# Second attention: the negated score maxima ride in spare rows of the stacked queries, brought there by DMA

## The chip, the cores and the metric

The kernel runs on one core of a Trainium2 chip. The metric is the device time of one execution in microseconds (us); three runs of the kernel before gave 334.95, 336.86 and 334.90 us, so a median of 334.95.

## The reference, cut to what matters

Two layers work on x, 4 sequences of 256 tokens of width 128. Each layer adds an attention over x or a 64-token context and a mixture of experts. The part that the change touches is the causal self-attention in the second layer's attention block (`a = _mha(..., masked=True)` below): 16 heads of 8 numbers, 256 queries by 256 keys, for 4 sequences.

```python
def _mha(xk, xv, xq, Wk, Wv, Wq, Wo, bo, masked):
    K = jnp.einsum('bse,hed->bhsd', xk, Wk)
    V = jnp.einsum('bse,hed->bhsd', xv, Wv)
    Q = jnp.einsum('bqe,hed->bhqd', xq, Wq)
    scores = jnp.einsum('bhqd,bhkd->bhqk', Q, K)
    sk = xk.shape[1]
    if masked:
        causal = jnp.triu(jnp.ones((xq.shape[1], sk), dtype=bool), k=1)
        scores = jnp.where(causal, -jnp.inf, scores)
    att = jax.nn.softmax(scores / jnp.sqrt(jnp.asarray(sk, scores.dtype)), axis=-1)
    out = jnp.einsum('bhqk,bhkd->bhqd', att, V)
    out = out.transpose(0, 2, 1, 3).reshape(out.shape[0], out.shape[2], -1)
    return jax.nn.relu(out @ Wo + bo)

x = x + _L0_xattn_ref(_layernorm(x), ctx_1024, ctx_1024, ...)
x = x + _L0_ffn_ref(_layernorm(x), ...)
# inside _L1_xattn_ref:
a = _mha(inputs, inputs, inputs, Wk1, Wv1, Wq1, Wo1, bo1, masked=True)
a = _layernorm(inputs + a, g1, b1)
c = _mha(context_seq, context_seq, a, Wk2, Wv2, Wq2, Wo2, bo2, masked=False)
x = x + _L1_xattn_ref(_layernorm(x), ctx_1024, ...)
x = x + _L1_ffn_ref(_layernorm(x), ...)
```

## The kernel before, in words

The four sequences are called batches 0 to 3; batches 0 and 1 are group 0, batches 2 and 3 group 1. Everything runs in one pass over a hand-made list of steps: `steps` states which step needs which, `parts` gives each step's stages (an engine and an assumed duration each), and `schedule` is a list planner that walks a model clock and writes, for PE, ACT, DVE and POOL, one fixed order of stages. Among the steps that can start it takes the most urgent one: `urgency` adds the longest path still behind a step, minus `GROUP_LEAD` times its group, plus a bonus from the table `PRESSING`. The planner also hands out six of the eight PSUM banks (128 x 512 numbers each); the other two collect sums, one for each group. At run time every engine obeys its order, and semaphores make it wait for what it needs. SP, which issues the DMAs, has an order of its own, written by hand in the block `@block.sync`.

Attention number 1 (`a == 1` in the code) is the causal one. Queries and keys are split into f16 high and low parts and stacked: a head takes a slot of 32 partitions, of which 24 hold the three products high by high, low by high and high by low, and the last 8 are zero. Four heads stand on the 128 partitions, and four such quads side by side make up the 16 heads: `QS` holds the queries (partitions x group x quad x tokens), `kbs` the keys of one batch, laid out so that a head's block is zero in the other heads' slots. For each batch there are these steps:

- `kblocks`: DVE copies the stacked keys into `kbs` (L1341, four copies, one for each slot of 32 partitions).
- `max`, units 0 to 11: PE makes scores with queries on the partitions (L921 or L925, the causal mask on top by L928), and DVE takes the largest for each head (L1400) into `MX`.
- `negmax`: DVE negates the maxima and splits them into a bf16 high and low part (L1407, L1408, tile `MP`), PE transposes them (L936), and ACT copies them out of PSUM to `MT` (L1175). A row of `MT` belongs to a head, a column to a query.
- `scores`, units 0 to 15, one for each head: PE makes the scores with keys on the partitions. L961 and L962 multiply keys by queries (256 and 128 columns: the causal half is left out), L963 and L964 add the negated maximum of the head, by a product of `MT` with a column of `headsel` that selects the head's high and low rows, and L966 adds the causal mask twice. ACT then takes the exponential twice, once to f16 (L1185) and once in f32 (L1188).
- `plow` (even units, DVE) or `plow_pool` (odd units, POOL): the low part of the exponentials, by one subtraction (L667).
- `pv`: PE multiplies by the values (nine small products at L808 to L810), and `out_norm` (L1420, L1422 on DVE) divides at the end of a batch.

An even unit holds its bank until DVE's `plow` has read it, an odd unit until ACT is done. There are three buffers of exponentials (`NPV`), so ACT's unit n waits for `pv` of unit n - 3. The lines that order a unit's start are these, on PE:

```python
                    if u == 0:
                        pe.wait_ge(negT_ready, nth[("negmax", a, b)])
                        pe.wait_ge(masks1_ready if a == 1 else masks0_ready, 1)
```

The first attention (`a == 0`) and the third (`a == 2`) run over the context with keys of their own (`KBX`) and add their maxima by a product with `pairsel` (L954).

Where the planner foresees PE waiting, `keep_running` puts products of constants into the gap (L819), whose results nothing reads.

## Time and profile before

| what | value |
|---|---|
| median of 3 runs | 334.95 us |
| the profiled execution's own time | 333.4 us |
| span of its instructions | 331.1 us |
| PE, DVE, ACT, POOL busy | 288.2, 258.6, 209.3, 153.0 us |
| causal attention, from the first `scores` to the last `pv` | about 126 to 199 us |

The span runs from the first to the last instruction; the execution's own time is 2.3 us longer. Busy time counts an instruction from start to end. Matmuls are pipelined, so two that overlap count once, and the distance between two starts says what one costs in a stream. A row of a timeline names the start, the duration, the engine, the line, the operation, the output and inputs with their shapes, and in brackets how long the engine sat idle before it and what ended that.

### The profile page before, as it was taken

Reading aid. Unit: us, or ns where it says so; the run is one execution under the profiler, and the core shown is the slowest. Engines: PE = TensorE matmul, PEld = TensorE weight load, DVE = VectorE, ACT = ScalarE, POOL = GpSimd, SP = SyncE. Lnnn points to the kernel's source line nnn. Section 1 sums busy time; section 2 is a strip of 40 time slices with the busy share of each in tenths; the row PEclk is TensorE's granted clock in tenths of the full one; section 3 lists DMA queues with packets and bytes.
Section 4 is the critical chain, followed back from the end, with each engine's and each line's share of the span. In section 5 each row is a group of like instructions: output and inputs, shape, how many; then the busy total and the mean of one; then the engine's idle time right before and its main releaser. Section 6 shows DMA issues by size and latency. Waiting matters only on the chain.

```text
span 331.1 us, 8921 instructions
## 1 busy us (share of the span) xinstructions
PE 288.2 (87%) x3475; PEld 221.1 (67%) x3475; DVE 258.6 (78%) x694; ACT 209.3 (63%) x442; POOL 153.0 (46%) x157
## 2 busy tenths in 40 slices
PE   5688858799999898989998998774989999999994
PEld 5555747646666645877776786543755999759993
DVE  3699977887575797979999487789699996893932
ACT  3675973446577658878868999235863658745561
POOL 9901899647542111345434354214423576432451
PEclk9999975779999999999999999799799999999998
DMA  7700323432500000000000000000004002040211
GB/s 239 270 2 1 98 79 114 132 108 67 213 0 2 0 0 4 2 2 2 2 2 3 2 2 3 2 0 2 1 3 163 31 2 98 2 190 2 101 33 33
DMA packets 6609, 16.64 MB, mean 50 GB/s; under 512 B 676, under 2 KB 2984, under 8 KB 6568
## 3 DMA queue, kind: packets, MB, share of 16 engines
q1 hardware_dynamic: 6568, 16.08, 14.1%
q8 instruction: 28, 0.46, 0.6%
q14 instruction: 13, 0.11, 0.1%
HBM read 10.83 MB, written 0.52 MB: 34 GB/s over the span
## 4 chain that ended last, share of the span: by engine, by line
PE 53%; DVE 30%; ACT 5%; issue 5%; POOL 4%; DMA 1%; SPq 0%; DVEq 0%; ACTq 0%
PE ps L808 8%; PE ps L810 7%; PE ps L809 7%; DVE MX L1400 6%; PE ps L1037 5%; DVE prl L667 3%; POOL prl L667 2%; DVE stat L1355 2%; PE ps L881 2%; PE ps L869 2%; PE ps L1129 2%; PE ps L870 2%; PE ps L1025 2%; PE ps L1099 2%; DVE pr L1576 2%
## 5 line engine op out<-in xcount | busy, mean ns | idle before, releaser
L667 POOL TENSOR_TENSOR prl<-pr,prh 128x384 f16<-128x384 f32 (+1 forms) x48 | 49.4, 1030 | 74.0 <-ACT pr L1188 74.0
L1185 ACT ACTIVATE prh<-ps 128x384 f16<-128x384 f32 (+1 forms) x96 | 51.2, 534 | 15.9 <-PE ps L966 6.0
L1400 DVE TENSOR_REDUCE MX<-ps 128x8 f32<-128x512 f32 (+2 forms) x80 | 52.0, 682 | 7.2 <-PE ps L911 4.5
L672 POOL TENSOR_TENSOR prl<-pr,prh 128x512 f16<-128x512 f32 x28 | 32.7, 1171 | 43.6 <-ACT prh L1225 43.6
L777 POOL TENSOR_TENSOR wl<-wraw,wh 128x512 f16<-128x512 f32 (+1 forms) x30 | 34.2, 1161 | 14.2 <-DVE wh L1288 14.2
L667 DVE TENSOR_TENSOR prl<-ps,prh 128x384 f16<-128x384 f32 (+1 forms) x48 | 28.6, 595 | 6.1 <-ACT ps L1188 5.7
L1576 DVE TENSOR_TENSOR pr<-ps,hr 128x512 f32<-128x512 f32 x28 | 19.0, 686 | 11.9 <-ACT hr L1219 10.7
L819 PE MATMUL ps<-cst 128*128 128x128 f32 x120 | 22.8, 331 | 4.7 <-DMA cst<-in_const 4.1
L1188 ACT ACTIVATE ps<-ps 128x384 f32<-128x384 f32 (+1 forms) x48 | 25.8, 538 | 0.0
L1188 ACT ACTIVATE pr<-ps 128x384 f32<-128x384 f32 (+1 forms) x48 | 25.6, 533 | 0.0
L1219 ACT ACTIVATE hr<-ps 128x512 f32<-128x512 f32 x28 | 16.5, 596 | 13.6 <-PE ps L810 12.8
L1225 ACT CAST prh<-pr 128x512 f16<-128x512 f32 x28 | 17.1, 620 | 12.5 <-DVE pr L1576 12.4
L819 PEld LDWEIGHTS ps<-cst 128*128 128x128 f32 x120 | 19.8, 237 | 6.8 <-DMA cst<-in_const 4.1
L808 PE MATMUL ps<-VSh,prh 128*128 128x9 f16 x192 | 20.3, 169 | 1.1 <-DVE prl L667 0.5
L808 PE MATMUL ps<-VBXh,prh 128*128 128x18 f16 x128 | 12.5, 174 | 9.6 <-POOL prl L667 6.8
L808 PEld LDWEIGHTS ps<-VSh,prh 128*128 128x128 f16 x192 | 16.5, 96 | 6.7 <-DVE prl L667 2.3
L810 PE MATMUL ps<-VSh,prl 128*128 128x9 f16 x192 | 19.9, 167 | 0.0
L809 PE MATMUL ps<-VSl,prh 128*128 128x9 f16 x192 | 19.9, 167 | 0.0
L808 PE MATMUL ps<-xs,wh 128*128 128x128 f16 x112 | 19.4, 219 | 0.0
L810 PE MATMUL ps<-xs,wl 128*128 128x128 f16 x112 | 19.4, 219 | 0.0
L809 PE MATMUL ps<-xs,wh 128*128 128x128 f16 x112 | 19.4, 219 | 0.0
L808 PEld LDWEIGHTS ps<-VBXh,prh 128*128 128x128 f16 x128 | 10.5, 98 | 12.9 <-POOL prl L667 8.7
(256 smaller groups left out, 1044.3 us busy)
## 6 DMA issues: line engine op xcount, KB each, us to landing
wraw<-in_weights SPq DMA_DIRECT2D x8, 768.0 KB, 4.1
wraw<-wh SPq DMA_DIRECT2D x6, 384.0 KB, 2.6
wraw<-wl SPq DMA_DIRECT2D x6, 384.0 KB, 3.0
wraw<-in_weights SPq DMA_DIRECT2D x2, 576.0 KB, 7.2
rowb<-in_rows SPq DMA_DIRECT2D x1, 708.0 KB, 4.8
wd<-in_down SPq DMA_DIRECT2D x1, 576.0 KB, 7.2
X<-in_x SPq DMA_DIRECT2D x2, 256.0 KB, 4.3
picks<-in_spread SPq DMA_DIRECT2D x1, 512.0 KB, 5.2
```

The lines of the kernel that those rows point to most:

```text
L667: return engine.tensor_tensor(prl[:, g, three, 0:width], whole, prh[:, g, three, 0:width], ALU.subtract)
L672: return engine.tensor_tensor(hlo[:, g, k % NPV, :], hh[:, g, k % 2, :], hhi[:, g, k % NPV, :], ALU.subtract)
L777: nc.gpsimd.tensor_tensor(wl[:, cols], wraw[:, i % 2, first:end], wh[:, cols], ALU.subtract).then_inc(w_ready, 1)
L808: nc.tensor.matmul(o, a[0], b[0], start=start, stop=False, **kw)
L809: nc.tensor.matmul(o, a[0], b[1], start=False, stop=False, **kw)
L810: return nc.tensor.matmul(o, a[1], b[0], start=False, stop=stop, **kw)
L819: nc.tensor.matmul(ps[b][:, 0:P], ident, consts("tri_q", P), start=True, stop=True)
L1185: nc.scalar.activation(high, src[:, 0:width], ACT.Exp, scale=SCALE[a]).then_inc(pr_ready, 1)
L1188: nc.scalar.activation(whole, src[:, 0:width], ACT.Exp, scale=SCALE[a]).then_inc(prh_ready, 1)
L1225: nc.scalar.copy(hhi[:, g, k % NPV, :], hh[:, g, k % 2, :]).then_inc(hi1_ready, 1)
L1400: nc.vector.tensor_reduce(o, src[:].rearrange("p (h k) -> p h k", h=heads), AX_X, ALU.max).then_inc(max_read, 1)
L1576: nc.vector.tensor_tensor(hh[:, g, k % 2, :], src[:], hr[:, g, k % 2, :], ALU.mult).then_inc(hid_ready[1], 1)
```

## The change

The eight spare rows of each slot now carry the maxima. ACT's copy of the stacked keys `k1` becomes an activation that adds a bias: in quad j, rows 2j and 2j + 1 of each slot's last eight get the constant 1024 (new columns `unit` of the constants). `MX` and `MP` change their layout so that the negated maxima, divided by 1024, come out of the transposition with a head's high and low part in two of the spare rows of its slot. ACT copies them to a new f16 tile `MTQ`, and four DMAs for each batch, one for each slot of eight partitions, bring them from `MTQ` to the spare rows of `QS`, each into all four quads. The key rows of 1024 pick a quad's own pair, so the product L961 of before (L976 now) yields score minus maximum by itself. The two selecting products of each unit, and `headsel`, go.

PE's unit 0 of a batch now waits until all four DMAs of that batch have landed, where it waited for ACT's copy. SP issues the DMAs after the last piece of weights, in the order in which ACT makes the copies, and each group of four waits for its copy; behind them on SP stand the DMA of `slots` and those of the spilled experts' weights.

The planner learns of this: `parts` gives the PE stage of a causal `scores` 0.3 in place of 0.46, the new `LANDS = 2.6` is added between a causal `negmax` and the steps behind it, `GROUP_LEAD` goes from 3.8 to 2.0, and 17 of the bonuses in `PRESSING` have new values (`stack` 173 to 573, `gate1` 767 to 233, `negmax` 1540 to 1465 and so on). So the order of all engines changes, mainly inside the causal attention.

```diff
-GROUP_LEAD = 3.8
+GROUP_LEAD = 2.0
...
+LANDS = 2.6
+UNIT = 1024.0
...
-        return [("pe", .46), ("act", .9 if e[1] == 1 else 1.12)]
+        return [("pe", .3 if e[1] == 1 else .46), ("act", .9 if e[1] == 1 else 1.12)]
...
-                    can[x] = max(can[x], can[e])
+                    can[x] = max(can[x], can[e] + (LANDS if e[:2] == ("negmax", 1) else 0.0))
...
+            for e in orders["act"]:
+                if e[:2] == ("negmax", 1):
+                    b = e[2]
+                    q0 = (b % 2) * S
+                    sp.wait_ge(negT_ready, nth[e])
+                    for h in range(4):
+                        pp = slice(SLOT * h + 3 * D, SLOT * (h + 1))
+                        sp.dma_start(QS[pp, b // 2, :, q0:q0 + S],
+                                     MTQ[pp, b, :].unsqueeze(1).broadcast_to([D, QUADS, S])).then_inc(in_rows[b], 16)
             sp.wait_ge(vctx_mm, nth[("vctx", 2)])
...
-                        pe.wait_ge(negT_ready, nth[("negmax", a, b)])
+                        if a == 1:
+                            pe.wait_ge(in_rows[b], 64)
+                        else:
+                            pe.wait_ge(negT_ready, nth[("negmax", a, b)])
...
-                        nc.tensor.matmul(o[:, 0:S], headsel[:, u:u + 1].broadcast_to([P, P]), mt, **kw)
-                        nc.tensor.matmul(o[:, S:S + P], headsel[:, u:u + 1].broadcast_to([P, P]), mt[:, P:S], **kw)
...
-                    nc.scalar.copy(headsel[:], consts("heads", H))
...
-                    nc.scalar.copy(stacked(*e[1:]), src[:]).then_inc(stack_ready, 1)
+                    if e[1] == "k1":
+                        nc.scalar.activation(stacked(*e[1:]), src[:], ACT.Identity,
+                                             bias=consts("unit", QUADS)[:, e[3]:e[3] + 1]).then_inc(stack_ready, 1)
+                    else:
+                        nc.scalar.copy(stacked(*e[1:]), src[:]).then_inc(stack_ready, 1)
...
-                    nc.scalar.copy(MT[:, e[2], :], src[:, 0:S]).then_inc(negT_ready, 1)
+                    nc.scalar.copy((MTQ if e[1] == 1 else MT)[:, e[2], :], src[:, 0:S]).then_inc(negT_ready, 1)
...
-                        o, heads = MX[:, b, 0, 4 * u:4 * u + 4], 4
+                        o, heads = MX[:, b, 0].rearrange("p (h j) -> p h j", h=4)[:, :, u], 4
...
-                    link(nc.vector.tensor_scalar(MP[:, b, :, 0:H], MX[:, b], -1.0, None, ALU.mult))
-                    nc.vector.scalar_tensor_tensor(MP[:, b, :, H:2 * H], MX[:, b], -1.0, MP[:, b, :, 0:H], ALU.mult,
-                                                   ALU.subtract).then_inc(neg_ready, 1)
+                    high, low, found, unit = MP[:, b, :, 0:H], MP[:, b, :, H:2 * H], MX[:, b], 1.0
+                    if a == 1:
+                        high, low = [MP[:, b].rearrange("p t (h r) -> p (t h) r", h=4)[:, :, 3 * D + i::2] for i in range(2)]
+                        found, unit = found.rearrange("p t (h j) -> p (t h) j", h=4), UNIT
+                    link(nc.vector.tensor_scalar(high, found, -1.0 / unit, None, ALU.mult))
+                    nc.vector.scalar_tensor_tensor(low, found, -1.0 / unit, high, ALU.mult, ALU.subtract).then_inc(neg_ready, 1)
...
+    r = np.arange(P)[:, None] % SLOT - 3 * D
+    const[:, 518:522] = np.where((r >= 0) & (r // 2 == np.arange(QUADS)), UNIT, 0.0)
```

Three places show what moves. On PE at the start of the causal attention, batch 0's `negmax` (L936), the stacking of group 1's queries (L869, L870) and the first unit of `scores` (L961 to L966) stood so before:

```order
L936 MATMUL ps<-identb,MP 128x128 x2
L869 MATMUL ps<-tH,picks 128x512
L870 MATMUL ps<-tL,picks 128x512
L961 MATMUL ps<-QS,kbs 128x256
L962 MATMUL ps<-QS,kbs 128x128
L963 MATMUL ps<-MT,headsel 128x256
L964 MATMUL ps<-MT,headsel 128x128
L966 MATMUL ps<-trib,identb 128x128 x2
```

In the changed kernel the same place reads as follows; L948 is the transposition, L881 and L882 are the stacking, L831 is filling, and L976 begins the first unit:

```order
L948 MATMUL ps<-identb,MP 128x128 x2
L831 MATMUL ps<-cst 128x128
L881 MATMUL ps<-tH,picks 128x512
L882 MATMUL ps<-tL,picks 128x512
L881 MATMUL ps<-tH,picks 128x512
L882 MATMUL ps<-tL,picks 128x512
L881 MATMUL ps<-tH,picks 128x512
L882 MATMUL ps<-tL,picks 128x512
L881 MATMUL ps<-tH,picks 128x512
L882 MATMUL ps<-tL,picks 128x512
L831 MATMUL ps<-cst 128x128
L976 MATMUL ps<-QS,kbs 128x256
```

All four stackings of group 1's queries now stand between the transposition and the first unit, which used to come after one of them.

The maxima of a batch are found while the batch before it is in its units. On DVE, between batch 2's last reduction and batch 3's first one, the order was: last reduction, negated maxima (MP), the last `plow` of batch 1, the key blocks of batch 3 (`kbs`), the `plow` of batch 2's unit 0, `out_norm` of batch 1, and the first reduction of batch 3.

```order
L1400 TENSOR_REDUCE MX<-ps 128x2
L1407 TENSOR_SCALAR MP<-MX 128x2x16
L1408 SCALAR_TENSOR_TENSOR MP<-MX,MP 128x2x16
L667 TENSOR_TENSOR prl<-ps,prh 128x384
L1341 COPY kbs<-hr 32x4x256 x4
L667 TENSOR_TENSOR prl<-ps,prh 128x384
L1420 RECIPROCAL rec<-ps 128x32
L1422 TENSOR_TENSOR lnx<-ps,rec 128x256
L1400 TENSOR_REDUCE MX<-ps 128x4
```

In the changed kernel, where L1428 and L1429 are the negated maxima, L670 is `plow`, L1440 and L1442 are `out_norm`, L1357 is the key blocks and L1417 the reduction:

```order
L1417 TENSOR_REDUCE MX<-ps 128x2
L1428 TENSOR_SCALAR MP<-MX 128x8x4
L1429 SCALAR_TENSOR_TENSOR MP<-MX,MP 128x8x4
L670 TENSOR_TENSOR prl<-ps,prh 128x384 x2
L1440 RECIPROCAL rec<-ps 128x32
L1442 TENSOR_TENSOR lnx<-ps,rec 128x256
L1357 COPY kbs<-hr 32x4x256 x4
L670 TENSOR_TENSOR prl<-ps,prh 128x384
L1340 TENSOR_TENSOR tL<-ps,tH 128x512
L670 TENSOR_TENSOR prl<-ps,prh 128x384
L1417 TENSOR_REDUCE MX<-ps 128x4
```

Two `plow` of batch 1 now stand behind the negated maxima instead of one, `out_norm` comes before the key blocks, and a `turn` (tL) and a second `plow` of batch 2 stand ahead of batch 3's first reduction.

On ACT, behind the copy of batch 3's negated maxima, there stood the exponentials of two units and then a `turn` (tH), the first of the two units being batch 2's last and the second batch 3's first:

```order
L1175 CAST MT<-ps 128x256
L1185 ACTIVATE prh<-ps 128x384
L1188 ACTIVATE pr<-ps 128x384
L1185 ACTIVATE prh<-ps 128x384
L1188 ACTIVATE ps<-ps 128x384
L1167 CAST tH<-ps 128x512
```

In the changed kernel the copy (to MTQ) is followed by batch 2's units 13 and 14, the `turn` and batch 2's unit 15:

```order
L1191 CAST MTQ<-ps 128x256
L1201 ACTIVATE prh<-ps 128x384
L1204 ACTIVATE pr<-ps 128x384
L1201 ACTIVATE prh<-ps 128x384
L1204 ACTIVATE ps<-ps 128x384
L1183 CAST tH<-ps 128x512
L1201 ACTIVATE prh<-ps 128x384
L1204 ACTIVATE pr<-ps 128x384
```

So batch 3's first unit has moved two units and a `turn` further behind the copy.

## Rows read from the trace of the kernel before

**Rows 1.** The page, part 4: the chain that ended last, by engine.

```profile
PE 53%; DVE 30%; ACT 5%; issue 5%; POOL 4%; DMA 1%; SPq 0%; DVEq 0%; ACTq 0%
```

**Rows 2.** Windows, one for each batch's stretch: busy time by engine, TensorE clock.

```profile
core 0: us, PE busy (x) PEld busy (x) DVE busy (x) ACT busy (x) POOL busy (x), PEclk, DMA share, GB/s
...
126.00:141.50 15.50, 15.50 (x224) 11.94 (x223) 12.49 (x25) 13.18 (x31) 5.48 (x6) 1.00 0.01 2
141.50:160.50 19.00, 17.24 (x303) 13.75 (x301) 16.87 (x31) 15.61 (x40) 8.21 (x9) 1.00 0.01 3
160.50:180.00 19.50, 17.73 (x285) 13.95 (x286) 19.05 (x44) 13.86 (x34) 8.74 (x10) 1.00 0.01 2
180.00:206.50 26.50, 24.97 (x426) 20.36 (x424) 18.35 (x40) 25.46 (x59) 11.69 (x12) 1.00 0.01 2
```

**Rows 3.** Groups by line and shape, 112 to 207 us: busy, mean, idle before.

```profile
L1185 ACT ACTIVATE prh<-ps 128x384 f16<-128x384 f32 x64 | 31.7, 496 | 10.6 <-PE ps L966 6.0 <-PE ps L810 3.4
...
L963 PE MATMUL ps<-MT,headsel 128*128 128x256 bf16 x64 | 17.4, 272 | 0.0
...
L1400 DVE TENSOR_REDUCE MX<-ps 128x4 f32<-128x512 f32 x16 | 10.7, 686 | 2.0 <-PE ps L928 1.9
```

**Rows 4.** Timeline of PE, one unit of scores and the next one's start.

```profile
139.77 0.27 PE L961 MATMUL ps<-QS,kbs 128*128 128x256 f16 x1
...
139.93 0.27 PE L963 MATMUL ps<-MT,headsel 128*128 128x256 bf16 x1
...
140.10 0.28 PE L966 MATMUL ps<-trib,identb 128*128 128x128 bf16 x2
140.21 0.27 PE L961 MATMUL ps<-QS,kbs 128*128 128x256 f16 x1
```

**Rows 5.** Timeline of SP: two DMA issues, one right behind the other.

```profile
0.72 0.46 SPq L693 DMA_DIRECT2D lni<-in_ctx  x1
1.24 0.44 SPq L694 DMA_DIRECT2D cst<-in_const  x1
```

**Rows 6.** Line L726, the two DMAs of the output, 256 KB each.

```profile
DMA to landing us min/median/max: 2.3/2.9/3.4
```

**Rows 7.** Timeline of DVE from 113 to 179 us, where batches begin and end.

```profile
115.31 3.68 DVE L1400 TENSOR_REDUCE MX<-ps 128x4 f32<-128x512 f32 x6
...
128.67 0.69 DVE L1400 TENSOR_REDUCE MX<-ps 128x4 f32<-128x512 f32 x1 [0.24 <-PE ps L928]
...
140.43 0.19 DVE L1408 SCALAR_TENSOR_TENSOR MP<-MX,MP 128x32 bf16<-128x32 f32 x1
...
143.25 0.56 DVE L667 TENSOR_TENSOR prl<-ps,prh 128x384 f16<-128x384 f32 x1 [1.37 <-ACT ps L1188]
143.72 3.09 DVE L1341 COPY kbs<-hr 32x1024 f16<-32x1024 f16 x4
...
148.09 0.69 DVE L1400 TENSOR_REDUCE MX<-ps 128x4 f32<-128x512 f32 x1
...
159.74 0.19 DVE L1408 SCALAR_TENSOR_TENSOR MP<-MX,MP 128x32 bf16<-128x32 f32 x1
...
163.88 0.68 DVE L1400 TENSOR_REDUCE MX<-ps 128x4 f32<-128x512 f32 x1
...
178.67 0.19 DVE L1408 SCALAR_TENSOR_TENSOR MP<-MX,MP 128x32 bf16<-128x32 f32 x1
```

**Rows 8.** Timeline of ACT: first and last copy to MT, and the next units.

```profile
125.40 0.40 ACT L1175 CAST MT<-ps 128x256 bf16<-128x256 f32 x1
...
126.96 0.50 ACT L1185 ACTIVATE prh<-ps 128x384 f16<-128x384 f32 x1
...
127.75 0.49 ACT L1185 ACTIVATE prh<-ps 128x384 f16<-128x384 f32 x1
...
179.27 0.37 ACT L1175 CAST MT<-ps 128x256 bf16<-128x256 f32 x1 [0.76 <-PE ps L936]
...
180.62 0.50 ACT L1185 ACTIVATE prh<-ps 128x384 f16<-128x384 f32 x1
```

More of the change, by code:

```diff
@@ L30 @@
 CONST = {"ident": 0, "tri_q": 128, "tri_k": 256, "signs": 384, "iota": 390, "heads": 398, "experts": 414,
-         "over": 422, "before": 425, "jump": 489, "home": 497, "nth": 505, "part": 508}
-NCONST = 518
+         "over": 422, "before": 425, "jump": 489, "home": 497, "nth": 505, "part": 508, "unit": 518}
+NCONST = 522
 ROUTED, SPILL = 7, 3
@@ L591, in build @@
         neg_mm, negT_ready = sem("neg_mm"), sem("negT_ready")
+        in_rows = [sem(f"in_rows{b}") for b in range(B)]
         sc_mm, pr_ready, prh_ready, pv_done = sem("sc_mm"), sem("pr_ready"), sem("prh_ready"), sem("pv_done")
```

9 lines of the change are left out of this document (5 added, 4 removed).

## The prediction

> **What bounds the kernel now.** I read the chain of waits first: PE holds 53% of the path that ends last, DVE 30%, ACT 5% [rows 1]. That is a mean over the span, so I went on to windows, one for each batch of the causal attention [rows 2]. The TensorE clock is granted in full in all four (1.00). In the first window PE is busy for 15.50 of 15.50 us and DVE for 12.49. In the second PE has 17.24 of 19.00 and DVE 16.87. In the third DVE leads with 19.05 of 19.50, ahead of PE's 17.73. In the last ACT does: 25.46 of 26.50, with DVE at 18.35. So the change takes work from an engine that is the limit in one window of four, beside DVE in another, and not the limit in the last two. The groups by line say the same: of the 10.6 us that ACT waits ahead of its 64 first exponentials 6.0 are for PE's last score product, and the batches' first reductions on DVE wait 1.9 us for PE [rows 3].
>
> **What is removed.** In a unit of `scores` the next unit's first product starts 0.44 us after this one's, and from the first selecting product to the mask product it is 140.10 - 139.93 = 0.17 us [rows 4]. The two products that go are therefore worth 0.17 us of PE's stream, not the 272 ns that one alone shows [rows 3], which overlaps its neighbours. 64 units make 64 x 0.17 = 10.9 us. They shorten the run only where something waits for PE.
>
> **What is added: a road of four DMAs.** Batch 0's copy ended at 125.80 and ACT began its first unit at 126.96 [rows 8]. Now four DMAs stand between them. SP issues one every 0.52 us (from 0.72 to 1.24) [rows 5], so the fourth leaves 1.55 us after the first. No DMA of 16 KB stands alone in this trace. The nearest are the output's, 256 KB, which landed 2.3 to 3.4 us after their issue [rows 6]; I take 2.0 for a sixteenth of the bytes, below the lower one. That makes 3.55 us from copy to rows. The ends are 2.3 (the four issues cost nothing) and 1.55 + 3.4 = 4.95.
>
> The Trainium skill (DMA: Bandwidth & Descriptors, section on the anatomy of one DMA) gives a fixed 2.0 us for each DMA, almost whatever its size, and warns that small transfers are all fixed cost. With it a landing is 2.0 + 0.04 us, the road 3.6 and the forecast 0.2 us higher. The output's 2.3 us at the low end agrees; no row here shows a small one.
>
> **The sum, from batch to batch.** DVE sets the pace between a batch's first reduction and its negated maxima, so I follow these marks [rows 7] and move them. A reduction takes 3.68 / 6 = 0.61 us, a `plow` 143.72 - 143.25 = 0.47, both from start to start [rows 7]; a unit takes ACT 127.75 - 126.96 = 0.79 [rows 8]; the two instructions of MP some 0.4.
>
> Start. Rows of batch 0 land at 125.80 + 3.55 = 129.35, ACT starts at 129.65 instead of 126.96. The four stackings that the planner put into the gap hide PE's share of that, not DVE's: batch 1's first reduction came 1.71 us after ACT's start (128.67). Now unit 0's `plow` and `pv` stand ahead of its product, so I add 0.45: 131.8, that is 3.1 late.
>
> Batch 1's loop. On DVE 12 reductions and 4 `plow` stand between the marks (5 before): 12 x 0.61 + 4 x 0.47 + 0.4 = 9.6 us, 0.1 more for a unit that is awaited, against 140.62 - 128.67 = 11.95. Of the 2.2 us that this is shorter, 0.47 is the `plow` that has moved behind MP and the rest is waiting for PE that goes. MP ends at 141.5: 0.9 late.
>
> First handover. Before, 148.09 - 140.62 = 7.5 us passed to the next first reduction, 3.09 of them the key blocks. Now: 1.3 to the end of the copy (0.8 as at batch 3 [rows 7, 8], and 0.5 more, as it stands behind unit 12 on ACT), 3.55 of road, 0.3 on PE, 0.8 of exponentials, and the 1.3 us that passed before between the key blocks' end at 146.81 and the reduction (`plow` and `out_norm`). That is 7.25; the key blocks run meanwhile. First reduction at 148.75: 0.65 late.
>
> Batch 2's loop. 12 reductions, 5 `plow` (6 before) and MP: 10.1 us instead of 159.93 - 148.09 = 11.8. MP ends at 158.85, 1.1 early. Here PE's relief has won all that it can, since the sum has no idle time left in it.
>
> Second handover. Before, only 163.88 - 159.93 = 3.95 us, because batch 2's units followed the copy at once. Now 1.35 to the copy's end, 3.55 of road, 0.3 on PE; then the order of DVE asks for unit 2's `plow` and a `turn` ahead of the reduction, which ACT delivers after three units and a copy of twice MT's columns (3 x 0.79 and an estimate of 0.5 from MT's 0.40 [rows 8], 2.9 us), and 0.47 for the `plow`: 8.55. First reduction at 167.4: 3.5 late.
>
> Batch 3's loop. 178.86 - 163.88 = 15.0 us before, without a gap; two `plow` and a `turn` (on DVE one pass as long as a reduction, so an estimate of 0.6) have left it: 13.45. MP ends at 180.85: 2.0 late.
>
> Last handover. The copy ends 0.8 us after MP, as before (179.64 against 178.86): 181.65. The rows land at 185.2, the first unit starts at 185.5 instead of 180.62: 4.9 late. Units 13 to 15 and a `turn` lie under the road (3 x 0.79 + 0.5 = 2.9 of 3.55 us), and of these the `turn` used to come later: 0.5 off, 4.4.
>
> Last window. ACT is full there; its 26.50 - 25.46 = 1.04 us of idle time are all that can be given back. So 3.4 us late, and the chains of both groups behind it (third attention, experts) pass that on.
>
> Costed at nothing: ACT's bias on eight stackings (an activation instead of a copy, both one pass over 128 x 512; an estimate of 0.1 us each way for each, or 0.8 in all, in the stretch before 126 us and beside PE's and DVE's work); the strided layouts of MX and MP (reductions with 2, 4 or 8 results for each partition have like times; an estimate of 0.1 us for each batch either way); four fillers more on PE, which stand in waits; SP's later DMAs, which wait until batch 3's copy and are read only in the expert layer behind the attentions. Outside the causal attention the order moves too (the third attention's key blocks come earlier, the last experts' `down` and `back` change places). Work stays the same there, and I take 0, with 1 us either way.
>
> The sum is made against the profiled execution's 333.4 us: 333.4 + 3.4 = 336.8. The median of the runs shown is 334.95, so for a median I say 334.95 + 3.4 = 338.3.
>
> **The rivals.** Faster: PE's relief reaches ACT. If ACT, not DVE, is last in the loops, the 6.0 us that it waits for the score product [rows 3] go, and the road hides under the units that ACT still has to do behind each copy (two or three, 1.6 to 2.4 us, with a `turn`). Only the start stays, 129.65 - 126.96 = 2.7 us. 2.7 - 6.0 = -3.3: 331.6. It decides if a batch's rows land before ACT has run out of units. For it: PE's 53% of the chain and the full first window. Against it: DVE's 19.05 of 19.50 and ACT's 25.46 of 26.50, which no product of PE shortens [rows 2]. 15%.
>
> No change: the four issues overlap, or the landing is quicker than the output's. With a road of 2.3 us each of four handovers is 1.25 shorter, 5.0 in all. Two of these run out of slack (in the second handover `out_norm` and the key blocks then come last, in the last one ACT's own units), so I count 3.1: 3.4 - 3.1 = +0.3, 335.3. Against it: the issues stood 0.52 us apart though SP waited for nothing [rows 5]. 27%. The Trainium skill, on the same page and section, puts the sequencer's dispatch of one DMA at some 50 ns, and by that rule the road would be 2.2 us and the time near this rival's 335.3; the 0.52 us of [rows 5] speak against it.
>
> Much slower: each DMA lands like the output's slower one. 3.4 for 2.0 us makes the road 4.95, and 4 x 1.4 = 5.6 us more: 343.9. For it: 32 short runs for each DMA, on 8 partitions only. Against it: the other DMA of the output took 2.3 [rows 6]. 10%.
>
> **How the numbers follow.** My forecast has 48%: 338.3, by itself from 335.5 to 341.5 (a road 0.7 us shorter or longer, at four places). The range for 8 in 10 reaches to the faster rival and most of the way to the slowest: 332.0 to 343.0. A measurement of this kernel tells about 1% from no change, 3.35 us, and the forecast lies on that edge. Half of it (0.24), the slowest rival (0.10) and the larger share of what lies between them make 0.42 for slower. The no-change rival and the other half, less a little, make 0.44. For faster 0.14, nearly all of the faster rival.
>
> **What would show it.** Right: the issues on SP stand about 0.5 us apart, four at a time; 3.3 to 3.8 us from the end of a copy to MTQ to the first product of the batch; DVE idle for 2 us or more in the second handover; a stretch of PE between copy and unit 0 in which it waits for a DMA; windows of batches 1 and 2 no longer than before, the two after these longer. Wrong: a road below 2.8 us, PE waiting at no unit 0, or batch 3's first unit before 182 us on the trace. The relief is judged apart: DVE's waits for PE's products in the loops should be gone.

## The result, and the profile after

The changed kernel takes 349.08 us (median of 10 runs) beside 335.87 us of the kernel before on the same chip: a ratio of 1.0417, 95% interval 1.0363 to 1.0472. The forecast was 338.3 us and the range ended at 343.0. A ratio, here and in the table of experiments, compares only executions in the faster of two states into which they fall, so it is not the quotient of the medians, and for e1 to e4 and e13 to e15 it rests on four such executions of the kernel before. The profiled execution has a span of 346.8 us, 15.7 more than before. Of these 15.3 lie between the end of ACT's copy for batch 0 and the end of its copy for the third attention's first batch (84.61 us, 69.27 before).

First the windows of that stretch, cut at the marks which the prediction moved: copy of batch 0, first reduction of batch 1, its negated maxima, first reduction of batch 2, and so on.

```profile
core 0: us, PE busy (x) PEld busy (x) DVE busy (x) ACT busy (x) POOL busy (x), PEclk, DMA share, GB/s
125.07:133.59 8.52, 6.15 (x46) 4.23 (x47) 2.01 (x5) 5.13 (x12) 0.91 (x1) 0.80 0.06 12
133.59:143.27 9.68, 9.28 (x143) 6.63 (x141) 9.61 (x19) 6.59 (x17) 3.66 (x4) 1.00 0.01 2
143.27:152.94 9.67, 6.15 (x86) 4.69 (x83) 5.21 (x12) 6.27 (x16) 3.65 (x4) 0.69 0.05 8
152.94:163.75 10.81, 10.52 (x174) 7.60 (x172) 10.40 (x20) 8.71 (x22) 4.57 (x5) 0.96 0.01 2
163.75:175.79 12.04, 6.43 (x96) 5.34 (x93) 5.11 (x12) 5.82 (x16) 2.73 (x3) 0.72 0.04 7
175.79:189.38 13.59, 11.80 (x150) 7.17 (x147) 13.11 (x32) 7.76 (x19) 6.04 (x7) 1.00 0.01 2
189.38:209.68 20.30, 16.17 (x244) 11.99 (x245) 10.56 (x23) 15.88 (x39) 6.57 (x8) 0.83 0.08 21
```

Read the first column after the window (its length), then the engines, then the clock. Rows 2, 4 and 6 are DVE's loops: DVE is busy for nearly all of them, as the prediction said. Rows 1, 3 and 5 are the handovers: no engine is busy for more than three quarters, and the granted clock, 1.00 in all of [rows 2], is 0.80, 0.69 and 0.72. The last row, ACT's window, has 0.83.

The road itself is in the chain of waits; here for batches 0 and 2. Columns: start, duration, what. The piece between the third issue and PE's product is the fourth DMA, from its issue to its landing.

```profile
125.09 0.82 SPq L719
125.95 0.72 SPq L719
126.72 0.68 SPq L719
127.44 2.03 DMA QS<-MTQ
129.51 0.28 PE ps L976
...
165.30 0.68 SPq L719
166.02 0.67 SPq L719
166.74 0.68 SPq L719
167.46 3.74 DMA QS<-MTQ
171.25 0.39 PE ps L976
```

Three issues in a row take 2.35 us (125.09 to 127.44) where 1.55 was taken from [rows 5]; the landing takes 2.03, and 2.0 was taken. From the end of the copy the roads are 4.4, 4.2, 5.9 and 4.2 us. Only batch 2's landing here was 3.74.

DVE's marks, which answer to [rows 7]: first reductions of batches 1, 2 and 3, and the ends of their negated maxima.

```profile
133.59 0.69 DVE L1417 TENSOR_REDUCE MX<-ps 128x4 f32<-128x512 f32 x1 [2.13 <-PE ps L940]
...
143.07 0.20 DVE L1429 SCALAR_TENSOR_TENSOR MP<-MX,MP 128x32 bf16<-128x32 f32 x1
...
152.94 0.69 DVE L1417 TENSOR_REDUCE MX<-ps 128x4 f32<-128x512 f32 x1 [0.59 <-PE ps L940]
...
163.55 0.20 DVE L1429 SCALAR_TENSOR_TENSOR MP<-MX,MP 128x32 bf16<-128x32 f32 x1
...
175.79 0.68 DVE L1417 TENSOR_REDUCE MX<-ps 128x4 f32<-128x512 f32 x1
...
189.18 0.20 DVE L1429 SCALAR_TENSOR_TENSOR MP<-MX,MP 128x32 bf16<-128x32 f32 x1
```

The groups by line and shape, which answer to [rows 3]: busy time, mean, idle time before them.

```profile
L1201 ACT ACTIVATE prh<-ps 128x384 f16<-128x384 f32 x64 | 32.0, 500 | 26.2 <-PE ps L979 19.9 <-PE ps L822 6.2
...
L976 PE MATMUL ps<-QS,kbs 128*128 128x256 f16 x64 | 19.9, 311 | 9.9 <-DMA QS<-MTQ 9.6
...
L1417 DVE TENSOR_REDUCE MX<-ps 128x4 f32<-128x512 f32 x16 | 10.2, 682 | 2.8 <-PE ps L940 2.7
```

ACT waits for PE's last score product 19.9 us, where it waited 6.0 [rows 3]. PE waits for the rows for only 9.6 us in all; the rest of the roads lies beside other work of PE. What the clock does to a unit stands in PE's timeline, which answers to [rows 4], first in a handover, at a granted clock of 0.50 (148.96 to 152.94 us), then late in the next one, where the clock has come back:

```profile
150.00 0.42 PE L976 MATMUL ps<-QS,kbs 128*128 128x256 f16 x1
...
150.53 0.42 PE L976 MATMUL ps<-QS,kbs 128*128 128x256 f16 x1
...
174.21 0.29 PE L976 MATMUL ps<-QS,kbs 128*128 128x256 f16 x1
...
174.50 0.27 PE L976 MATMUL ps<-QS,kbs 128*128 128x256 f16 x1
```

A unit without the selecting products takes 174.50 - 174.21 = 0.29 us of PE at the upper level (2.4 GHz), 150.53 - 150.00 = 0.53 at the lower (1.2 GHz), and with them, at the upper level, it had taken 0.44 [rows 4].

### The profile page after: what moved, and what is told of

It reads as the page before. It is cut to its first block, busy times and chain, and to the rows that moved or that the text cites. A ratio compares the mean times of both kernels' runs of the same rounds, so it can differ in the third digit from the quotient of the medians.

```text
span 346.8 us, 8696 instructions
## 1 busy us (share of the span) xinstructions
PE 291.1 (84%) x3355; PEld 219.2 (63%) x3355; DVE 257.9 (74%) x694; ACT 209.4 (60%) x441; POOL 153.5 (44%) x157
## 4 chain that ended last, share of the span: by engine, by line
PE 43%; DVE 27%; ACT 11%; issue 6%; POOL 4%; DMA 4%; SPq 3%; POOLq 0%; DVEq 0%; ACTq 0%
PE ps L820 6%; PE ps L822 5%; DVE MX L1417 5%; PE ps L821 5%; PE ps L1050 5%; ACT prh L1201 3%; DMA QS<-MTQ 3%; SPq L719 2%; PE ps L976 2%; DVE stat L1371 2%; POOL prl L670 2%; PE ps L979 2%; PE ps L831 2%; PE ps L893 2%; DVE pr L1596 2%
## 5 line engine op out<-in xcount | busy, mean ns | idle before, releaser
L670 POOL TENSOR_TENSOR prl<-pr,prh 128x384 f16<-128x384 f32 (+1 forms) x48 | 49.4, 1030 | 90.4 <-ACT pr L1204 90.4
L1201 ACT ACTIVATE prh<-ps 128x384 f16<-128x384 f32 (+1 forms) x96 | 51.6, 538 | 31.6 <-PE ps L979 19.9
L1417 DVE TENSOR_REDUCE MX<-ps 128x8 f32<-128x512 f32 (+2 forms) x80 | 50.8, 682 | 8.2 <-PE ps L923 5.4
L670 DVE TENSOR_TENSOR prl<-ps,prh 128x384 f16<-128x384 f32 (+1 forms) x48 | 28.6, 595 | 17.7 <-ACT ps L1204 17.5
L831 PE MATMUL ps<-cst 128*128 128x128 f32 x128 | 25.2, 339 | 5.7 <-DMA cst<-in_const 4.2
L976 PE MATMUL ps<-QS,kbs 128*128 128x256 f16 x64 | 19.9, 311 | 9.9 <-DMA QS<-MTQ 9.6
L831 PEld LDWEIGHTS ps<-cst 128*128 128x128 f32 x128 | 21.8, 244 | 8.1 <-DMA cst<-in_const 4.2
L820 PEld LDWEIGHTS ps<-VSh,prh 128*128 128x128 f16 x192 | 16.5, 97 | 10.1 <-POOL prl L670 6.1
L820 PE MATMUL ps<-VBXh,prh 128*128 128x18 f16 x128 | 12.7, 174 | 10.1 <-POOL prl L670 7.0
L979 PE MATMUL ps<-trib,identb 128*128 128x128 bf16 x128 | 20.1, 245 | 0.0
L822 PE MATMUL ps<-VSh,prl 128*128 128x9 f16 x192 | 19.9, 167 | 0.0
L821 PE MATMUL ps<-VSl,prh 128*128 128x9 f16 x192 | 19.9, 167 | 0.0
L820 PE MATMUL ps<-xs,wh 128*128 128x128 f16 x112 | 19.3, 219 | 0.0
```

The costliest lines, as they stand in the source:

```text
L670: return engine.tensor_tensor(prl[:, g, three, 0:width], whole, prh[:, g, three, 0:width], ALU.subtract)
L820: nc.tensor.matmul(o, a[0], b[0], start=start, stop=False, **kw)
L821: nc.tensor.matmul(o, a[0], b[1], start=False, stop=False, **kw)
L822: return nc.tensor.matmul(o, a[1], b[0], start=False, stop=stop, **kw)
L831: nc.tensor.matmul(ps[b][:, 0:P], ident, consts("tri_q", P), start=True, stop=True)
L976: nc.tensor.matmul(o[:, 0:S], kb[:, j, h, 0:P], QS[:, g, j, q0:q0 + S], start=True, stop=True)
```

## The experiments

Three things change at once: the products (P), the road (R) and the order (O). Seven of the eight combinations were run. Every kernel without the products also has the bias in ACT's copies and the new layouts of `MX` and `MP`, and e16_padded has these too; no run sets them apart (a copy of one quad takes ACT 0.71 us for 0.63, eight times, ahead of the stretch). The first table has the median of each and its ratio, with the 95% interval, to the kernel before on the same chip.

| kernel | products | road | order | median, us | ratio |
|---|---|---|---|---|---|
| before | kept | no | old | 335.87 | 1 |
| e7_old_order_no_road | gone | no | old | 335.97 | 1.0032 (0.9989 to 1.0074) |
| e3_no_road | gone | no | new | 340.47 | 1.0139 (1.0049 to 1.0228) |
| e1_order_only | kept | no | new | 344.59 | 1.0341 (1.0275 to 1.0408) |
| after | gone | yes | new | 349.08 | 1.0417 (1.0363 to 1.0472) |
| e2_old_order | gone | yes | old | 353.26 | 1.0577 (1.0433 to 1.0720) |
| e16_padded | as many, of constants | yes | new | 355.60 | 1.0611 (1.0527 to 1.0694) |
| e5_two_queues | gone | shorter | new | 345.68 | 1.0311 (1.0233 to 1.0389) |
| e6_keep_pe_paced | gone | PE kept busy | new | 346.38 | 1.0321 (1.0216 to 1.0427) |
| e4_keep_pe | gone | PE kept busy | new | 351.03 | 1.0526 (1.0408 to 1.0645) |
| e9_per_slot | gone | by slot | new | 346.46 | 1.0352 (1.0251 to 1.0453) |
| e10_per_slot_old_order | gone | by slot | old | 348.13 | 1.0374 (1.0299 to 1.0450) |
| e13_max_first | gone | yes | new, maxima ahead | 353.01 | 1.0524 (1.0458 to 1.0591) |
| e14_max_first_per_slot | gone | by slot | new, maxima ahead | 358.80 | 1.0673 (1.0561 to 1.0785) |
| e15_twice | doubled | no | old | 343.84 | 1.0246 (1.0185 to 1.0308) |
| e8_lands | gone | yes | LANDS 4.4 | 359.16 | 1.0742 (1.0645 to 1.0838) |
| e11_table_only | kept | no | table alone | 346.24 | 1.0306 (1.0231 to 1.0382) |
| e12_lands_only | kept | no | LANDS alone | 373.87 | 1.1177 (1.1057 to 1.1298) |

The second has the stages of the causal attention, read off the DVE and ACT timelines of each profile as above (us; the first from the end of batch 0's copy, the last to the end of the copy for the third attention's first batch). "Predicted" is the prediction's own marks; in the last stage it is 16.21 of before plus what the lateness still grew by, 3.4 - 2.0. Each other column is one profiled execution; e3's took 342.58 us, where its median is 340.47, and e1's 342.82, where its median is 344.59.

| stage | before | predicted | after | e1 (O) | e3 (P, O) | e7 (P) | e2 (P, R) |
|---|---|---|---|---|---|---|---|
| to the first reduction of batch 1 | 2.87 | 6.0 | 8.52 | 5.50 | 5.00 | 2.47 | 7.98 |
| loop of batch 1 | 11.95 | 9.7 | 9.68 | 9.83 | 9.69 | 12.08 | 12.49 |
| first handover | 7.47 | 7.25 | 9.67 | 8.07 | 7.13 | 6.72 | 9.81 |
| loop of batch 2 | 11.84 | 10.1 | 10.81 | 11.01 | 10.85 | 12.87 | 11.53 |
| second handover | 3.95 | 8.55 | 12.04 | 9.68 | 8.18 | 4.06 | 8.51 |
| loop of batch 3 | 14.98 | 13.45 | 13.59 | 13.87 | 13.75 | 14.60 | 15.58 |
| to the third attention's copy | 16.21 | 17.6 | 20.30 | 18.16 | 18.89 | 16.82 | 20.78 |
| sum | 69.27 | 72.65 | 84.61 | 76.12 | 73.49 | 69.62 | 86.68 |

**The order alone, e1_order_only.** The kernel before with after's planner numbers.

```diff
-GROUP_LEAD = 3.8
+GROUP_LEAD = 2.0
+LANDS = 2.6
-PRESSING = {...}
+PRESSING = {...}
-        return [("pe", .46), ...
+        return [("pe", .3 if e[1] == 1 else .46), ...
```

> The kernel before with the planner's numbers of after (GROUP_LEAD, PRESSING, LANDS, 0.3 for a causal unit): the selecting products are back and no DMA brings rows, but every engine keeps after's order. Theory ROAD (the wait for the rows costs, by its length) and theory CLOCK (the waits also take the granted clock of PE down to 1.2 GHz for a stretch, and slower products cost as much again) both expect no long wait at unit 0, a granted clock near 1.00 from 125 to 195 us and 335 to 339 us. Theory ORDER (the new order, with units 0 of a batch behind more of the rest, is what costs) expects 343 us or more.

3.4% over before. ROAD and CLOCK, as they were stated, both miss: without any DMA the order costs 6.85 us of the stretch: 5.7 in the second handover, 2.6 at the start, 2.0 in the last stage and 0.6 in the first handover, of which the loops give back 4.1. The granted clock is 0.82 in the second handover, though nothing waits for rows there, and 1.00 in the other stages. And its loops are within 0.3 us of after's, with the selecting products in them. The first line is before's first loop, the others are e1's three:

```profile
128.67:140.62 11.95, 11.95 (x182) 9.24 (x181) 10.42 (x19) 10.11 (x24) 4.65 (x6) 1.00 0.01 2
...
132.22:142.05 9.83, 9.68 (x144) 7.24 (x143) 9.76 (x19) 6.85 (x18) 3.65 (x4) 1.00 0.01 2
...
150.12:161.13 11.01, 11.01 (x192) 9.14 (x191) 10.70 (x21) 8.48 (x20) 4.58 (x6) 1.00 0.01 3
...
170.81:184.68 13.87, 12.92 (x176) 8.73 (x173) 13.19 (x31) 7.91 (x20) 5.92 (x7) 1.00 0.01 3
```

So it was the order that shortened the loops, not the products that went. In its first loop PE has 144 products where before has 182: the order has moved units of the batch, with their `plow`, out of the loops into the start (58 products for 25) and the second handover (106 for 65).

**The old order with the road, e2_old_order.** The reverse edit: after with before's numbers.

> The kernel after with the planner's numbers of before: the DMAs and the new products stay, every engine keeps before's order. ROAD and CLOCK expect the four roads of 4.2 us or more to stand open in this order too: 346 to 353 us, granted clock below 0.9 in at least two of the windows from 125 to 195 us. ORDER expects the loss to go: 337 us or less.

5.8% over before, 0.3 us past the upper end of what ROAD and CLOCK expected, with a granted clock of 0.61, 0.83 and 0.55 in the start and the handovers: ORDER falls as the whole cause. It is 1.6% over after, with intervals that overlap a little: with a road the new order is no worse, and probably better.

**No road, e3_no_road.**

```diff
-            for e in orders["act"]: ... sp.dma_start(QS[...], MTQ[...]) ...
-                            pe.wait_ge(in_rows[b], 64)
+                            pe.wait_ge(negT_ready, nth[("negmax", a, b)])
-ACT.Exp, scale=SCALE[a])
+ACT.Exp, scale=SCALE[a] / (64.0 if a == 1 else 1.0))
```

> The kernel after without its sixteen DMAs: unit 0 of a batch waits for ACT's copy, as in before. The maxima are left out of the scores, and the exponential's scale is divided by 64 so that it stays finite; instructions and order are else those of after. ROAD and CLOCK expect the relief of PE alone: 329 to 334 us, granted clock near 1.00. ORDER expects 341 us or more.

340.5, between the two expectations. Against after the road costs 2.8%, some 9.3 us; against e1 the lighter units save 2.0% in this order. The stage table says where the lighter units help: 0.50, 0.94 and 1.50 us in the start and the handovers, where three to six units stand in a row on PE, and only 0.14, 0.16 and 0.12 in the loops; the last stage is 0.73 longer. The granted clock is not near 1.00, as ROAD and CLOCK expected: it is 0.82 and 0.79 in the two handovers and 0.82 in the last stage, with no rows to wait for. So the road alone does not account for the lower clock of after.

**The products alone, e7_old_order_no_road.** The same edit on e2_old_order.

> The kernel after with before's order and without the DMAs (unit 0 waits for ACT's copy; the maxima are left out of the scores, and the exponential's scale is divided by 64): what the removed products alone are worth. If PE's relief reaches the end of a batch: 329 to 333 us beside 335.9 of before. If DVE and ACT hold it back: 334.5 to 338 us.

0.3% above before, with an interval that includes no change: 128 products less on PE are worth nothing measurable there, and against this kernel the road of e2_old_order costs 5.4%. The loops, with DVE and the clock:

```profile
127.39:139.47 12.08, 11.40 (x173) 7.64 (x171) 10.96 (x21) 10.94 (x27) 5.48 (x6) 1.00 0.01 2
...
146.19:159.06 12.87, 11.94 (x184) 8.17 (x184) 11.27 (x22) 10.19 (x26) 5.47 (x6) 0.87 0.01 1
...
163.12:177.72 14.60, 12.59 (x186) 8.67 (x184) 14.43 (x35) 10.60 (x25) 6.87 (x8) 0.99 0.01 2
177.72:194.54 16.82, 15.74 (x230) 11.85 (x231) 10.40 (x23) 14.99 (x37) 6.38 (x7) 0.81 0.01 2
```

and what ACT waits for ahead of its 64 first exponentials:

```profile
L1189 ACT ACTIVATE prh<-ps 128x384 f16<-128x384 f32 x64 | 32.1, 501 | 10.1 <-PE ps L967 5.6 <-PE ps L813 4.0
```

5.6 us for the last score product, 6.0 before. Two windows have a granted clock of 0.87 and 0.81 where before has 1.00, so PE, with less to do, is slower for part of it. By the stage table these two are together 1.6 us longer than in before, and the five at 0.99 or more together 1.3 shorter. So even at the full clock little of the 10.9 us comes through, and the windows of lower clock take that back; no run held the clock to set it apart.

**The products put back under the road, e16_padded.** Two products of constants ahead of L976, overwritten by it.

```diff
+                        sel = identb[:, u:u + 1].broadcast_to([P, P])
+                        nc.tensor.matmul(o[:, 0:S], sel, trib[:].rearrange("p a k -> p (a k)"), start=True, stop=True)
+                        nc.tensor.matmul(o[:, S:S + P], sel, trib[:, 1, :], **kw)
```

> The kernel after with two products of constants in each causal unit, of the shapes of the selecting products that were taken away (they are overwritten, so the output stays). It sets the relief apart under the road. If the shorter units are worth under the road what they are worth in after's order without it (e1_order_only less e3_no_road, 2.0% of before): 353 to 358 us. If PE, kept busier, holds a granted clock that gives the relief back: 346 to 350 us.

355.6: the lighter units are worth 1.9% under the road, as they are without it (2.0%). The road costs 2.7% with the heavier units (e16 against e1) and 2.8% with the lighter ones. So in the new order the parts add up: order +3.4%, road +2.7%, products -1.9%.

**The products made twice, e15_twice.** The kernel before, with a first pair of selecting products ahead of L961.

> The kernel before with each unit's two selecting products made twice (128 more products; the first pair is overwritten): 64 x 0.17 = 10.9 us more of PE's stream. If PE's stream is what ends the loops, as the prediction's relief assumed: 342 to 347 us. If it is not, as e7_old_order_no_road says: 335 to 338 us.

2.5% slower: 8.2 of the 10.9 us added to PE's stream come through (6.2 to 10.3 by the interval). PE's stream is at its limit in places of the old order (busy for all 11.95 us of before's first loop, and for all 13.13 of this kernel's); work added there counts, and work taken away does not. DVE and ACT right behind PE would explain that, and so would the lower clock of e7; no run decides between them. An engine with 53% of the chain [rows 1] does not say what a lighter one would give.

**The road by slot, e9_per_slot and e10_per_slot_old_order.** Units 0 to 3 wait for one DMA each and read their own 32 partitions.

```diff
+                    if a == 1 and u < 4:
+                        pe.wait_ge(in_rows[b][u], 16)
...
+                        own = slice(SLOT * h, SLOT * (h + 1)) if u < 4 else slice(0, P)
+                        nc.tensor.matmul(o[:, 0:S], kb[own, j, h, 0:P], QS[own, g, j, q0:q0 + S], start=True, stop=True)
```

> The kernel after, where units 0 to 3 of a batch each wait only for the DMA of their own slot and multiply only that slot's 32 partitions (a head's keys are zero in the others). The road to unit 0 is then one landing, some 2.1 us, instead of 4.3. In e3_no_road unit 0 started 1.9 to 2.4 us behind the copy without any DMA, since after's order has other work there. So if the road's length is what e3_no_road took away, nearly all of that comes back: 339.5 to 342.5 us. If a landing alone, or the DMAs' presence, costs as well: 344 to 348 us.

> e2_old_order with the same waits by slot: before's order has little work between copy and unit 0, so four landings of 2.1 us stand open: 341 to 345 us beside 336 of e7_old_order_no_road and 353 of e2_old_order. If a wait costs more than its length (a lower granted clock behind it): 346 to 349 us.

In e9 unit 0 starts 2.1 to 2.5 us behind the copy, and PE's wait for the rows at these products is all but gone, 0.7 us in all for 9.6:

```profile
PE ps L977 <- DMA QS<-MTQ: 0.7, 4, 0.2
```

Yet 346.5: not the first expectation, by which the road to unit 0 was what e3_no_road took away, but the second. PE's timeline for batch 0 shows where the gain went.

```profile
128.28 0.28 PE L977 MATMUL ps<-QS,kbs 32*128 32x256 f16 x1 [0.21 <-DMA QS<-MTQ]
129.01 0.28 PE L977 MATMUL ps<-QS,kbs 32*128 32x256 f16 x1 [0.17 <-DMA QS<-MTQ]
129.74 0.28 PE L977 MATMUL ps<-QS,kbs 32*128 32x256 f16 x1 [0.18 <-DMA QS<-MTQ]
130.44 0.28 PE L977 MATMUL ps<-QS,kbs 32*128 32x256 f16 x1 [0.15 <-DMA QS<-MTQ]
...
131.61 0.59 PE L933 MATMUL ps<-kbs,QS 128*128 128x512 f16 x1
```

Unit 0 starts early, but the next batch's first maximum (L933) stands behind six units, and unit 3 still needs the fourth DMA, 4.4 us behind the copy. From unit 0 to the next first reduction it takes 4.4, 4.8 and 6.1 us, where after takes 4.1, 4.0 and 4.5. The two handovers have a clock of 0.64 and 0.68, below after's; whether the products on 32 partitions have a part in that was not tested. In the old order the wait by slot gives 2.0% back, with intervals that just touch and 7.6 us of PE's waits left; at 3.4% or 11 us above e7 it stays in the second expectation, a wait that costs more than its length.

**Two queues, e5_two_queues.** Two of the four DMAs go to ACT's queue, right behind its copy.

```diff
+                    if e[1] == 1:
+                        sc.wait_ge(negT_ready, n)
+                        for h in range(2, 4): ... nc.scalar.dma_start(QS[...], MTQ[...]).then_inc(in_rows[b], 16)
```

> The kernel after, with two of each batch's four DMAs issued by SP and two by ACT, right behind its copy. If the issues on one queue make the road long (0.72 us apart, landing 2.03 us behind the fourth), it falls from 4.3 to some 2.8 us and four roads give back up to 4 x 1.5 = 6 us less what two issues cost on ACT: 343 to 347 us. If the DMAs are served one after the other wherever they are issued: 348 to 351 us.

345.7: inside the first expectation, 1% below after, though the intervals overlap. The road did not fall to the 2.8 us expected: unit 0 starts 3.7 to 4.3 us behind the copy. PE waits for the rows only once (1.7 us, batch 0); in the other batches the `pv` that stands ahead of unit 0 comes late, since ACT's issues, 0.70 to 1.57 us each, hold up the exponentials behind them. In the second batch two held it from 146.46 to 148.15:

```profile
146.46 1.57 ACTq L1198 DMA_DIRECT2D QS<-MTQ  x2
148.15 0.49 ACT L1209 ACTIVATE prh<-ps 128x384 f16<-128x384 f32 x1 [1.71 <-PE ps L822]
```

**Maxima under the road, e13_max_first and e14_max_first_per_slot.** The orders are changed by hand behind the planner.

```diff
+    for b, early in ((0, 6), (1, 3), (2, 2)):
+        moved = [("max", 1, b + 1, u) for u in range(early)]
+        for engine, ahead in (("pe", ("scores", 1, b, 0)), ("dve", ("plow", 1, b, 0))):
+            rest = [e for e in orders[engine] if e not in moved]
+            at = rest.index(ahead)
+            orders[engine] = rest[:at] + moved + rest[at:]
```

> The kernel after with one change of order on PE and DVE: the first 6, 3 and 2 maxima of batches 1, 2 and 3 stand ahead of unit 0 of the batch before, so that they lie under the road instead of behind it. If the road is dear because after's order puts 5 to 6 units, which need the rows, ahead of the next batch's first maximum: first reduction of batch 1 within 1.5 us of the copy (8.5 in after), and 338 to 343 us. If ACT, which has no units to do under a road, is what the road costs: 346 to 350 us.

> e13_max_first with the waits by slot of e9_per_slot. If both shorten the same wait, no more than 1 us below e13_max_first; if the late slots 1 to 3 were what kept e9_per_slot from its gain: 3 us or more below the better of the two, 336 to 341 us.

The first reduction of batch 1 comes 2.3 us behind the copy (8.5 in after), yet the copy of batch 1 ends 20.10 us behind batch 0's, 19.64 in after: the loop has grown from 9.68 to 16.24. What DVE did early it gave back by waiting. ACT's 16 units, and the last maxima that stand between them on PE, set the end, and ACT waits longer for score products than in after (19.9):

```profile
ACT prh L1207 <- PE ps L985: 25.1, 11, 6.6
```

In the next batch the moved maxima hold PE back until the key blocks are done (151.5; unit 0 of batch 1 began at 154.36, 7.3 us behind its copy). So it is slower, 353.0, and slower still with the waits by slot, 358.8, both above every expectation. That DVE stands still under a road is not what makes it dear. That ACT has nothing to do under it would fit these runs, but no run gave ACT work there.

**PE kept busy, e4_keep_pe and e6_keep_pe_paced.** A semaphore for each DMA, and products of constants between the waits for them: 2, 3, 3 and 3, then 0, 2, 2 and 1.

```diff
+                            for h, n_fill in enumerate((0, 2, 2, 1)):
+                                for _ in range(n_fill):
+                                    nc.tensor.matmul(ps[fill][:, 0:P], ident, consts("tri_q", P), start=True, stop=True)
+                                pe.wait_ge(in_rows[b][h], 16)
```

> The kernel after, with PE kept busy while it waits for the rows: a semaphore for each DMA, and 2, 3, 3 and 3 products of constants before the waits for the four landings of a batch (some 0.2 us each at the higher clock). CLOCK expects a granted clock of 0.95 or more in the windows from 125 to 195 us and 341 to 345 us. ROAD alone expects the clock to matter little: 347.5 to 350 us. ORDER expects no change: 348 to 350 us.

> The kernel after with products of constants on PE between the landings of a batch's rows, 0, 2, 2 and 1 of them (0.39 us each), so that they end before the last landing, where e4_keep_pe's 11 ran up to 2.3 us beyond it. CLOCK expects the first reduction 2.6 to 2.9 us behind unit 0's start as in e4_keep_pe (4.0 in after) and, with that, 344 to 346.5 us. ROAD alone expects 348 to 350 us.

e4 is above every expectation. Behind batch 0 its 11 filling products took 2.6 us at a granted clock of 1.00, near the 0.2 us each expected; behind batch 1 they took 4.2, mostly at 0.50, and ran past the landing: unit 0 began 6.6 us behind its copy, 4.25 in after. The handovers have 0.84 and 0.85, not the 0.95 that CLOCK expected. Paced, in e6, the windows of the start and the first handover are

```profile
126.42:133.79 7.37, 6.67 (x56) 4.55 (x57) 2.01 (x6) 4.50 (x11) 0.71 (x1) 1.00 0.06 11
...
143.47:152.41 8.94, 7.10 (x96) 6.07 (x93) 5.12 (x11) 5.99 (x16) 3.25 (x4) 0.81 0.05 9
```

at 1.00 and 0.81 instead of 0.80 and 0.69, and 1.15 and 0.73 us shorter than after's. The second handover (0.70 for 0.72) and the last stage (0.83 for 0.83) keep their clock. In the time this is 346.4, in CLOCK's expectation and 1% below after, again with intervals that overlap. The clock is part of the price, a smaller one than the wait: CLOCK holds as an addition, not as the main cause.

**The planner's numbers, e8_lands, e11_table_only and e12_lands_only.** LANDS at 4.4 in after; PRESSING and GROUP_LEAD of after in before; LANDS and the 0.3 in before.

> The kernel after with LANDS = 4.4 in the planner, the road that the trace shows, instead of 2.6; order alone changes. If the loss comes from a planner that was told too short a road (work that could lie under it stands behind unit 0): 342 to 346 us. If the road is longer than anything that can lie under it: 347 to 352 us.

> The kernel before with after's PRESSING and GROUP_LEAD alone (LANDS and the 0.46 as before, selecting products kept, no DMAs). If the table makes the order that cost 7 us in e1_order_only: 341 to 345 us. If it is LANDS, which has the planner put other work ahead of unit 0: 334 to 338 us.

> The kernel before with LANDS = 2.6 and the 0.3 of a causal unit alone (PRESSING and GROUP_LEAD as before, selecting products kept, no DMAs). If LANDS makes the order that cost 7 us in e1_order_only: 341 to 346 us. If it is the table: 334 to 338 us.

All three are slower than any expectation allowed. The truer landing time made it 3% slower than after, though PE waits for the rows for only 2.7 us in all, 9.6 in after. Of the two halves of the new numbers, the table alone costs 3.1% and LANDS alone 11.8%, together 3.4%: their costs do not add up, and neither half can be blamed by itself. Where the time of these three goes was not followed up.

No version beat the kernel before; the nearest, e7_old_order_no_road, leaves out the maxima.

## Why the prediction was wrong

Its sum for the profiled execution was 3.4 us; the spans differ by 15.7. The stage table splits the difference, and four steps of the sum failed: the spacing of the issues, the stretch from the rows to the next first reduction, the last window, and what the loops owe to the products.

- **The road** was right in kind and too short. The step that failed is "SP issues one every 0.52 us": these DMAs, with 32 short runs each, hold SP for 0.67 to 0.82 us and stand 0.72 to 0.86 apart. Four roads of 4.4, 4.2, 5.9 and 4.2 us instead of 3.55 make 4.6 us: 2.6 of them are the spacing, and 1.7 the one landing of 3.74 us in this execution. The row it was taken from, 0.44 to 0.46 us, was one of several: in the same trace SP's issues took from 0.33 to 0.81 us. The landing of 2.0 us was right (2.03 to 2.07 for seven of the eight in after and e2), but no row gave it: it was set below the output's 2.3, and the first load of that trace, 128 KB and nearer in size, landed in 2.4, so that it hit owes something to luck. The much slower rival had the length nearly right (4.95) for the wrong reason, a slow landing. The Trainium skill (DMA: Bandwidth & Descriptors, section on the anatomy of one DMA, there of DMAs that GpSimd issues) has a fixed 2.0 us, and the landings here agree with it; its 50 ns of dispatch is no measure of the 0.67 to 0.82 us for which SP's queue is held here.
- **From the rows to the next first reduction** the prediction had 2.45, 2.4 and 3.7 us, and 4.1, 4.0 and 4.6 were measured: another 4.2 us. Two things were missed, as the windows from unit 0 to the reduction show, three of after and then three of e3, which has no road:

```profile
129.51:133.59 4.08, 4.08 (x36) 3.20 (x37) 0.56 (x1) 3.07 (x8) 0.91 (x1) 0.58 0.01 2
148.96:152.94 3.98, 3.98 (x32) 3.02 (x33) 1.53 (x5) 2.53 (x6) 0.92 (x1) 0.50 0.00 0
171.25:175.79 4.54, 4.54 (x51) 3.96 (x52) 1.73 (x4) 3.53 (x9) 0.91 (x1) 0.67 0.00 0
...
130.89:133.97 3.08, 2.74 (x38) 2.16 (x36) 0.56 (x1) 3.08 (x9) 0.71 (x1) 1.00 0.01 3
147.50:150.79 3.29, 3.29 (x38) 2.44 (x35) 3.18 (x7) 2.42 (x6) 1.79 (x2) 0.61 0.03 5
165.22:169.82 4.60, 4.60 (x53) 4.02 (x50) 4.17 (x10) 3.41 (x9) 1.00 (x1) 0.63 0.01 4
```

Some 2.4 of the 4.2 us are there without a road: the order's own work was sized too small, and it runs at the full clock in the first of the three and at 0.61 and 0.63 in the others. Beyond e3, after takes 1.0 and 0.7 us more in the first two and none in the third. In after PE is busy for all three windows, at 0.58, 0.50 and 0.67, and a unit of 0.29 us then takes 0.53. That [rows 2] showed 1.00 was read as a property of the stretch; it was one of a PE that was busy for at least 90% of each window, and the same trace has a granted clock of 0.68 from 50 to 75 us. The Trainium skill (TensorE: Matmul & The Clock Gate, section on HAM oscillation) tells of PE's clock dropping to the lower rate in a kernel whose PE waits for DMAs, and the trace agrees: 0.80, 0.69 and 0.72 in the handovers, 1.00 in the first and third loop. But such waits are not the only thing that goes with a lower clock here: e3 has 0.82 and 0.79 in two handovers without one, and e1, with the products kept, 0.82 in one.

- **The last window** was to give back 1.04 us, since ACT was taken to be full there. From batch 3's negated maxima to the third attention's copy it took 2.7 us more than predicted, at a clock of 0.83, and ACT was busy for only 15.88 of its 20.30 us (14.84 of 16.21 before). 0.7 of that is the road; e1 and e3 are 0.6 and 1.3 us over the predicted 17.6 without any road.
- **The loops** came out near the prediction (9.68 for 9.7, 13.59 for 13.45, 10.81 for 10.1), but for another reason than the one given. "The rest is waiting for PE that goes" is wrong: e1 has the same loops with the products in place, and e7 the old loops without them. The order shortened the loops, and paid for it in the handovers. The sign that it named for the relief came without being one: in after DVE's 2.7 us of waits for PE stand at the first reductions and not within the loops, but so do e1's 1.4, with the products kept. What the products are worth in the new order, 2%, lies in the handovers.
- **The faster rival**, PE's relief reaching ACT, needed rows that land before ACT runs out of units; ACT waits 19.9 us. In the old order the relief is worth nothing (e7). **The no-change rival** needed issues that overlap; they do not.
- **The second handover** as an order that asks for a `turn` and a second `plow` ahead of the reduction was seen rightly: e3 has 8.18 us there without a road, twice the 3.95 of before. What the prediction did not ask was what the order alone would cost, 3.4% with the products and 1.1% without them.
- **Costed at nothing:** from the third attention's copy to the end the profiles of before and after differ by 1.1 us (136.0 and 137.1), within a little of the 1 us allowed. SP's later DMAs never came into a chain that I read.

The road's cost can be divided by these profiles of one execution each. Over the start and the two handovers after is 9.9 us longer than e3: 8.3 because unit 0 starts later behind the copy (4.4, 4.2 and 6.0 us for 1.9, 2.4 and 2.1), 1.6 behind that start. By the ratios the whole road costs 9.3 us, and e9 shows that a quick unit 0 is not enough, as the units behind it need the other rows.

What stays open: how much easing the road is worth, as three ways of it gave 2 to 4 us each, with intervals that overlap after's; what lowers the clock in the handovers of e1 and e3; and why the removed products are worth nothing in the old order, slack in DVE and ACT or the lower clock.

## What to carry to other kernels

A product that is replaced by a DMA inside a chain of batches is paid for at every batch: count the issues on the one queue by a row of the same shape, and ask what the engine behind the rows (here ACT) has to do meanwhile. A granted clock of 1.00 in the profile belongs to the load that it shows; where a change makes TensorE wait, or takes work from it, take the work behind that at the lower level too. Before crediting a shorter loop to the work removed, run the new order with that work still in it.

## What the runs showed of the hardware that was not expected

An issue on SP of a DMA of 16 KB in 32 runs of 512 bytes took 0.67 to 0.82 us of the queue, against 0.44 to 0.46 of [rows 5]; what makes it longer was not tested:

```profile
L719 SPq DMA_DIRECT2D QS<-MTQ x16: 673/677/817, 125.1 to 192.3; - x16
```

The same issue from ACT took 0.70 to 1.57 us of ACT (e5_two_queues). TensorE's granted clock was 0.81 in a window of e7_old_order_no_road in which PE was busy for 15.74 of 16.82 us and waited for no rows, where [rows 2] has 1.00 with the heavier units.
